# Splitting the first fp8 weight load and holding the later loads behind it

## The edit

The load of chunks 0 and 1 of wf8 becomes two loads. SyncE waits until chunk 0 has landed before it issues ctxn, chunk 1 and everything behind them. On ScalarE the size of chunk 0 moves ahead of the exps of block 0, and the sizes of chunks 1 and 2 each move up to the place that the chunk before had. GpSimd's order stays; ScalarE and GpSimd wait for chunk 1 by a semaphore of its own.

```diff
             load(x[:, :], "x")
             load(w0[:, :], "w0")
-            load(wf8[:, 0:2, :], "wf8", t["wf8"][:, 0:2, :])
+            load(wf8[:, 0, :], "wf8", t["wf8"][:, 0, :])
+            sp.wait_ge(LD["wf8"], 16)
             load(ctxn[:, :], "ctxn")
+            load(wf8[:, 1, :], "wf8_next", t["wf8"][:, 1, :])
             load(wf8[:, 2:4, :], "wf8_late", t["wf8"][:, 2:4, :])
...
             def weight_size(c):
...
+                if c == 1:
+                    act.wait_ge(LD["wf8_next"], 16)
...
             queries0(0)
             queries0(1)
+            weight_size(0)
             probs(0)
             queries0(2)
-            weight_size(0)
+            weight_size(1)
             probs(1)
             probs(2)
...
             probs(3)
-            weight_size(1)
+            weight_size(2)
             probs(4)
             out0_copy(0)
             probs(5)
             probs(6)
             out0_copy(1)
             probs(7)
-            weight_size(2)
             out0_copy(2)
             weight_size(3)
...
             def weight_scale(c):
...
+                if c == 1:
+                    pool.wait_ge(LD["wf8_next"], 16)
```

More of the change, by code:

```diff
@@ L137, in flamingo_block @@
         QP1, O1 = [A, O], [A, O]
-        LD = {n: sem("ld_" + n) for n in ("x", "mask1", "cst", "w0", "ctxn", "maskb", "wf8", "wf8_late", "wo0", "ctxt", "wkv1",
+        LD = {n: sem("ld_" + n) for n in ("x", "mask1", "cst", "w0", "ctxn", "maskb", "wf8", "wf8_next", "wf8_late", "wo0", "ctxt", "wkv1",
                                           "wq1", "wo1", "wlow", "wup")}
```

## The computation

```python
x = x + tanh(g_xattn[0]) * L0_xattn(layernorm(x), ctx, mask, ...)   # 8 heads of 8, 4 windows of 128 columns
x = x + tanh(g_ffn[0])   * L0_ffn(layernorm(x), w, scales)          # fp8-quantized linear, 512 -> 512
x = x + tanh(g_xattn[1]) * L1_xattn(layernorm(x), ctx, ...)         # 32 query heads, 8 key heads
x = x + tanh(g_ffn[1])   * L1_ffn(layernorm(x), A, B, Wr, br)       # 8 low-rank experts, soft router

def quantize_fp8(x, scale):
    return jnp.clip(x / scale, -448.0, 448.0).astype(jnp.float8_e4m3fn)
# L0_ffn: quantize x and w, multiply, quantize the product
```

## The kernel as it stood

| | |
|---|---|
| time, median of 3 | 72.06 us (72.03 to 72.08) |
| profiled execution | 72.0 us |
| its span on the slowest core | 70.2 us (cores 69.4 to 70.2) |
| PE busy | 61.3 us (87%) |
| DVE busy | 47.6 us (68%) |
| ACT busy | 39.1 us (56%) |
| POOL busy | 27.0 us (38%) |
| chain that ended last | PE 52%, DVE 26%, ACT 8%, issue 5%, POOL 3% |
| DMA | 5.87 MB, busy in the first 14 of 40 slices |

### One profiled run, no edit

The page is one execution under the profiler, slowest core; times in us unless marked ns, Lnnn a source line. Parts: engine busy times, 40 slices in busy tenths (PEclk is TensorE's granted clock), DMA queues, the critical chain, the costliest instruction groups (busy, mean ns, idle before and its releaser), DMA issues.

```text
span 70.2 us, 1317 instructions; the slowest of 8 cores (69.4 to 70.2 us)
## 1 busy us (share of the span) xinstructions
PE 61.3 (87%) x436; PEld 36.5 (52%) x436; DVE 47.6 (68%) x121; ACT 39.1 (56%) x144; POOL 27.0 (38%) x41
## 2 busy tenths in 40 slices
PE   5999997799978899997998999997998998988530
PEld 1334657466644477433752797784555544345300
DVE  0084989697999689969499835568898944092340
ACT  0710339999996869843493211999999411031200
POOL 6421022998989994040000300058858600003000
PEclk9999999999999999999999999999999999999999
DMA  0999999997998100000000000000000000000003
GB/s 5 281 96 161 231 390 410 384 175 106 252 284 321 72 8 0 0 0 0 9 0 0 0 0 0 0 0 0 9 0 0 0 0 0 0 0 0 0 31 118
DMA packets 2247, 5.87 MB, mean 84 GB/s; under 512 B 385, under 2 KB 833, under 8 KB 1986
## 3 DMA queue, kind: packets, MB, share of 16 engines
q1 hardware_dynamic: 1952, 5.65, 30.1%
q10 hardware_dynamic: 290, 0.15, 0.7%
HBM read 5.54 MB, written 0.26 MB: 83 GB/s over the span
## 4 chain that ended last, share of the span: by engine, by line
PE 52%; DVE 26%; ACT 8%; issue 5%; POOL 3%; DVEq 1%; ACTq 0%; POOLq 0%
PE SC L215 9%; PE SC L191 9%; PE PT L234 6%; PE SC L338 6%; DVE probt L693 4%; DVE nmax L682 4%; PE O L279 3%; PE O L322 3%; ACT prob L491 3%; PE A L279 2%; DVE bn L617 2%; POOL rs L878 2%; PE PT L471 2%; PE SC L394 2%; PE A L322 2%
## 5 line engine op out<-in xcount | busy, mean ns | idle before, releaser
L493 ACT ACTIVATE prob<-SC,nmax 128x128 f32<-128x128 f32 x32 | 11.3, 458 | 2.8 <-DVE nmax L682 2.8
L682 DVE TENSOR_REDUCE nmax<-SC 128x4 f32<-128x512 f32 x16 | 10.7, 683 | 3.2 <-PE SC L215 3.1
L878 POOL TENSOR_TENSOR rs<-ve,halfm 128x1 f32<-128x1 f32 x4 | 2.5, 622 | 20.5 <-DVE ve L621 20.5
L491 ACT ACTIVATE prob<-SC,nmax 128x128 f32<-128x128 f32 x32 | 9.2, 468 | 2.0 <-DVE nmax L682 2.0
L883 POOL TENSOR_TENSOR prob<-prob,prec 128x512 f32<-128x512 f32 x7 | 7.2, 1040 | 7.9 <-DVE prec L687 7.9
L234 PE MATMUL PT<-w,prob 128*128 128x128 f32 x56 | 9.1, 285 | 0.9 <-POOL prob L883 0.4
L693 DVE COPY probt<-PT 128x512 f32<-128x512 f32 x14 | 9.5, 679 | 0.4 <-PE PT L234 0.3
L493 ACT ACTIVATION_READ_ACCUMULATOR prob<-SC,nmax 128x1 f32 x32 | 9.3, 299 | 0.0
L234 PEld LDWEIGHTS PT<-w,prob 128*128 128x128 f32 x56 | 5.9, 140 | 4.9 <-ACT prob L491 1.7
L191 PE MATMUL SC<-warm_src 128*128 128x512 bf16 x19 | 7.2, 539 | 0.9 <-POOL warm_src L920 0.9
L215 PE MATMUL SC<-k,q 64*128 64x256 f32 x32 | 4.3, 399 | 0.5 <-ACT prob L491 0.5
(11 more groups left out here) (170 smaller groups left out, 113.8 us busy)
## 6 DMA issues: line engine op xcount, KB each, us to landing
wf<-in_wf SPq DMA_DIRECT2D x2, 512.0 KB, 9.2
wq<-in_wq SPq DMA_DIRECT2D x1, 1024.0 KB, 11.3
wo<-in_wo SPq DMA_DIRECT2D x1, 1024.0 KB, 15.6
wkv<-in_wkv SPq DMA_DIRECT2D x1, 512.0 KB, 10.9
wlow<-in_wlow SPq DMA_DIRECT2D x1, 272.0 KB, 15.5
x<-in_x SPq DMA_DIRECT2D x1, 256.0 KB, 2.9
ctxn<-in_ctxn SPq DMA_DIRECT2D x1, 256.0 KB, 9.2
ctxt<-in_ctxt SPq DMA_DIRECT2D x1, 256.0 KB, 11.0
```

The lines of the kernel that those rows point to most:

```text
L491: last = act.activation(out, src, ACT.Exp, bias=nmax[:, n, h:h + 1])
L493: last = act.activation(out, src, ACT.Exp, bias=nmax[:, n, h:h + 1], accum_out=psum_[:, n - BANKS, h:h + 1])
L682: dve.tensor_reduce(nmax[:, n, :], SC[n % S_BANKS][:, :].rearrange("p (h j) -> p h j", h=BH), AX_X, ALU.max, negate=True).then_inc(S["nmax ...
L878: pool.tensor_tensor(rs[:, n:n + 1], ve[:, n:n + 1], halfm[:, :], ALU.pow).then_inc(S["rs"], 1)
```

## Measured

Slower: a run takes 0.75% more time than it did.

| | before | after |
|---|---|---|
| median of 14 executions each | 72.09 us (72.00 to 73.85) | 73.81 us (72.22 to 77.32) |
| ratio after / before | | 1.0075, 95% interval 1.0055 to 1.0094 |
| executions with a core below a granted clock of 0.98 | none in the profiled one | 9 of 14 (18 of 112 cores) |
| profiled execution, spans of the cores | 69.4 to 70.2 us | 74.2, 69.7, 69.7, 70.9, 69.9, 69.3, 69.8, 73.0 us (cores 0 to 7) |

The ratio leaves out the executions in which cores ran long at a lower granted clock, and that is why it is closer to 1 than the two medians. By the ratio the kernel became slower by 0.75%, which is 72.09 x 1.0075 = 72.6 us.

What follows compares the result with a forecast made beforehand. The prediction took a chain through ScalarE to bound the first attention stage, with GpSimd's weight work off it. Moving sizes summed to 0.61 - 0.61 = 0 and DMA was expected just in time: 72.1 us, range 71.7 to 72.9.

Steps and rivals of the forecast that it cites:

- Forecast 72.1 us, no change as the likeliest case: Whole kernel: 72.1 us predicted; chances 0.39 within 0.2%, 0.24 faster and 0.37 slower by over 0.2%.
- Chunk 0's size goes into idle time, chunk 1's takes its place, sum zero: ScalarE, first attention stage: 0.61 us fits 1.97 us idle before the exps; chunk 1's size costs the same, 0.61 - 0.61 = 0.
- Chunk 0 lands by 5 to 6.5 us when alone: First weight transfer: 256 KB alone should land by 5 to 6.5 us, in time for a size at about 8.1.
- Chunk 1 at 9.5 to 11.3 us, just before it is wanted: Loads issued about 3 to 4 us later, at 231 to 390 GB/s, land before chunk 1 is wanted at 11.3 us.
- way to the other side: Strongest slower case: chunk 1 lands at 12 us or later and ScalarE stands before the exps of block 1.
- A late chunk shifts every block behind it, for about 72.8 us: After a ScalarE stall before the exps of block 1, every later block shifts, giving about 72.8 us.
- GpSimd's earlier start only adds to slack: GpSimd's fp8 weight work: rounding starts some 3 us earlier, off the chain, only adding to slack of 5.6 us.

## Review

### Why the prediction was right and wrong

The main cause of the 0.75%: chunk 1 of the fp8 weight reaches some cores after ScalarE wants it. SyncE issues it only when chunk 0 has landed, and ScalarE now computes its size |w| in front of the second group of exps, at about 11.3 us. In the profiled execution ScalarE stood still there on three of eight cores, for 1.02, 1.68 and 2.09 us, and the kernel is as slow as its slowest core. On two of the three TensorE's clock fell as well, and that execution took 76.05 us. The 0.75% comes from the five executions in which no core fell below a clock of 0.98. They were not profiled, but their slowest cores took 70.4 to 71.1 us, which fits the core with the wait of 1.02 us and a clock of 0.996 in the profile (70.9 us; before, the cores took 69.4 to 70.2). Two runs show that it takes both halves of the change. With the held loads but the sizes in their old places the kernel took 72.14 us against 72.10 of before (ratio 1.001, 0.999 to 1.003). With the sizes in their new places but no hold it took 71.99 (ratio 1.000, 0.998 to 1.001).

Point by point:

- **Forecast 72.1 us, no change as the likeliest case.** The comparison gives 1.0075, about 72.6 us: inside the stated range of 71.7 to 72.9, but slower, which had a chance of 0.37 against 0.39 for no change. The median of all executions, 73.81 us, lies outside the range.
- **Chunk 0's size goes into idle time, chunk 1's takes its place, sum zero.** Right at the exps; a gain at the end of the stage was overlooked (last point). ScalarE had 1.97 us of idle time there, and in the changed kernel the size fits into it on all eight profiled cores. When chunk 0's size alone was moved and the others were left in place, the time between the first two groups of exps fell from 1.98 to 1.37 us and the kernel to 71.18 us (ratio 0.989). Moving the other sizes up hands this gain back, even with no stall: on core 1 of the changed kernel, which did not wait, the time between the two groups is 11.86 - 9.88 = 1.98 us again.
- **Chunk 0 lands by 5 to 6.5 us when alone.** Only half right. The next issue, which waits for chunk 0, came at 5.28 to 5.67 us on four cores, and at 6.66 to 7.11 on the other four. The prediction blamed the low rates of the third and fourth slice on many transfers in flight. With only chunk 0 and, until 4.2 us, the weight w0 issued ahead of it in flight of the weights, core 0 still saw only 75 and 63 GB/s, from 3.7 to 7.4 us.
- **Chunk 1 at 9.5 to 11.3 us, just before it is wanted.** This is the step that failed. On three cores it was ready at 12.4 to 13.1 us. The forecast had 4.5 to 4.8 us from the landing of chunk 0 to that of chunk 1 (5 to 9.5 and 6.5 to 11.3). On these cores chunk 0 landed at 6.6 to 7.1 us, and chunk 1, issued at 7.0 to 7.5 us, took 5.4 to 5.8 us more, so that it was 5.8 to 6.2 us from landing to landing. On core 0 the two transfers stood in a row as 5.22 and 5.83 us of the chain. The estimate left no slack for the spread of the cores, although the time is that of the worst of eight. The prediction's way to the other side, chunk 1 at 12 us or later, is what happened.
- **A late chunk shifts every block behind it, for about 72.8 us.** Right where the clock stays up, too small where it falls. Core 3 waited 1.02 us and kept its clock. From its first exps to the first result of the next layer (tile y) it took 27.91 - 9.90 = 18.01 us, against 17.19 before: 3.16 - 1.98 = 1.18 us more between the first two groups of exps, less about 0.3 us that the end of the stage gives back (last point). Core 0 waited 2.09 us. From its first exps to y it took 31.26 - 9.48 = 21.78 us; core 1, without a wait, took 26.75 - 9.88 = 16.87. The time between the first two groups of exps accounts for 4.23 - 1.98 = 2.25 us of the 4.91 us, and the other 2.66 us passed while TensorE was granted 0.50 of its clock (1.2 of 2.4 GHz) from 14.5 to 20.5 us. The engine had been idle for 2.71 us before that. In 14 executions 18 of 112 cores were below a mean clock of 0.98; with the sizes put back in their old places it was 0 of 80. Four extra activations in the old kernel, which made a pause of 2.58 us with the loads untouched, brought it on all 16 cores of two executions, and 76.36 us. The Trainium skill, page "TensorE: Matmul & The Clock Gate", section "HAM oscillation — how this bites in real kernels", tells of a kernel in which each wait on a transfer throws the matmul clock back to half. By that rule a late chunk costs more than its lateness, and this trace agrees on cores 0 and 7; core 3 was idle for 1.64 us and kept 0.996.
- **GpSimd's earlier start only adds to slack.** Wrong, in the kernel's favour, by about 0.3 us. Before, VectorE rounded the last chunk while GpSimd was still at work, and its two operations took 1.06 and 0.98 us, right in front of tile y. After, GpSimd had finished, and they took 0.69 each. VectorE and GpSimd in the kernel before (core 3), and VectorE in the changed one (core 4):

```profile
25.04 1.06 DVE L699 SCALAR_TENSOR_TENSOR wt<-wa,ws 128x512 f32<-128x512 f32 x1 [0.27 <-issue]
25.64 0.93 POOL L917 TENSOR_SCALAR wq<-wu 128x512 bf16<-128x512 bf16 x1
26.13 0.98 DVE L702 SCALAR_TENSOR_TENSOR wu<-wa,wt 128x512 bf16<-128x512 f32 x1
27.03 0.86 DVE L766 SCALAR_TENSOR_TENSOR y<-SC,cst,maskb 128x256 f32<-128x256 f32 x2
```

```profile
25.31 0.69 DVE L703 SCALAR_TENSOR_TENSOR wt<-wa,ws 128x512 f32<-128x512 f32 x1 [0.29 <-issue]
26.04 0.69 DVE L706 SCALAR_TENSOR_TENSOR wu<-wa,wt 128x512 bf16<-128x512 f32 x1
...
26.96 0.88 DVE L770 SCALAR_TENSOR_TENSOR y<-SC,cst,maskb 128x256 f32<-128x256 f32 x2 [0.23 <-PE SC L396]
```

Before, y started the moment VectorE was free; after, it waits 0.23 us for TensorE. From the first exps to y it was 27.03 - 9.84 = 17.19 us before, and 16.87 on core 1 after. The Trainium skill, "GPSIMD Engine Reference", section "Key points", names contention between the two engines at SBUF when VectorE's instruction has two SBUF inputs, which these two have; the trace agrees, with 0.98 against 0.69 us. When chunk 0's size alone was moved, the same term explains why the gain was 0.92 us and not 0.6: 0.61 us at the exps, and about 0.3 here (26.19 - 9.87 = 16.32 us from the first exps to y on its core 7, 0.87 less than before). There only the second operation was short, 0.69 instead of 0.98 us, and y followed it at once.

So in this stage the cores without a wait are a little better off than before, and the kernel is slower all the same. What stays open is why chunk 0 alone took 3.7 us on some cores and 5.5 on others, and why chunk 1, issued at 7.03 and 7.04 us, took 5.4 us on one core and 4.4 on another; no run took that apart. Nor did any run try chunk 1 issued ahead of the hold.

### What to carry to other kernels

Swapping equal pieces of work on the chain gains nothing; a gain needs a place that becomes empty, and here that was to move the first size and leave the others. When a load is held back behind another, add both transfer times and compare the sum on the worst core, not the median one, with the moment at which the data is wanted. Leave slack for that spread wherever the wait would leave TensorE idle, since a pause there can also cost its clock: here half the clock for some 6 us on core 0, and 2.66 us on top of the wait.

### What was not expected of the hardware

- A pause of TensorE that is no longer than another can end differently: 1.55 us of idle time in the old kernel with two more activations was followed by half clock on three cores, and by the full clock on cores 0, 1, 5 and 7, of one and the same execution.
- Having little else in flight did not make one transfer fast at the start of the kernel. The 256 KB of chunk 0 were issued at 1.62 us, and the issue that waited for them came 3.66 us (core 2) to 5.49 us (core 7) later. Core 0 moved 75 and 63 GB/s in two of the slices meanwhile, with a DMA share of 0.6 and 0.2, where later slices have over 300. Its next loads were issued at 6.86 us and later, and its slice from 7.4 to 9.3 us shows 19 GB/s.
- Two-input operations of VectorE on 128x512 fp32 took 0.98 to 1.06 us beside GpSimd's work and 0.69 us without it, and the GpSimd clip beside them took 0.93 instead of 0.61 us.
